# Expert stage of a fused transformer kernel: second products two tiles behind the first, with the high and low parts of the hidden rows in other places

**Trace summary.** The page is one execution under the profiler, slowest core; times in us unless marked ns, Lnnn a source line. Parts: engine busy times, 40 slices in busy tenths (PEclk is TensorE's granted clock), DMA queues, the critical chain, the costliest instruction groups (busy, mean ns, idle before and its releaser), DMA issues.

```text
span 1260.8 us, 36431 instructions
## 1 busy us (share of the span) xinstructions
PE 1024.3 (81%) x13489; PEld 812.8 (64%) x13489; DVE 882.3 (70%) x2484; ACT 879.2 (70%) x1832; POOL 864.5 (69%) x983
## 2 busy tenths in 40 slices
PE   0569899994989349999999999999999998349960
PEld 0445677773445237888888787878878786237850
DVE  5689788886787676666777576666767676448755
ACT  0559899993666347888888787878888788237750
POOL 1170699994576735767767988878888888727771
PEclk9759655555999559999999999999999999569995
DMA  9996000000122100111221222312122221223316
GB/s 226 254 283 150 6 16 16 16 17 9 26 41 45 25 1 14 31 34 28 31 48 31 64 29 40 56 33 59 34 54 40 36 56 34 62 77 96 102 58 200
DMA packets 181538, 78.15 MB, mean 62 GB/s; under 512 B 116137, under 2 KB 177620, under 8 KB 181371
## 3 DMA queue, kind: packets, MB, share of 16 engines
q1 hardware_dynamic: 161563, 61.71, 22.8%
q0 software_dynamic: 4544, 8.67, 2.2%
q10 hardware_dynamic: 15264, 5.51, 1.8%
HBM read 19.54 MB, written 30.47 MB: 40 GB/s over the span
## 4 chain that ended last, share of the span: by engine, by line
PE 46%; POOL 7%; DVE 4%; issue 3%; DMA 1%; ACT 1%; SPq 0%; POOLq 0%; DVEq 0%; ACTq 0%
PE bank L1430 12%; PE bank L1476 6%; PE bank L1462 4%; PE bank L1458 4%; PE bank L1459 4%; PE bank L1460 4%; PE bank L2064 4%; PE bank L1502 3%; PE bank L1447 3%; POOL tokens L1323 2%; PE bank L2077 2%; DVE X L2161 1%; POOL outputs L2183 1%; POOL attention_pl_l L1223 1%; POOL attention_pl_c L1223 1%
## 5 line engine op out<-in xcount | busy, mean ns | idle before, releaser
L1748 DVE TENSOR_REDUCE attention_negmax<-bank 128x2 f16<-128x410 f32 x256 | 137.7, 579 | 151.6 <-PE bank L1447 151.6
L1223 POOL TENSOR_TENSOR attention_pl_l<-attention_probs_l,attention_ph_l 128x512 f16<-128x512 f32 x128 | 148.6, 1161 | 88.2 <-ACT attention_ph_l L1605 86.0
L637 POOL TENSOR_TENSOR attention_probs_l<-attention_probs,attention_probs_h 77x512 f16<-77x512 f32 x128 | 145.5, 1154 | 52.6 <-ACT attention_probs_h L719 48.3
L1223 POOL TENSOR_TENSOR attention_pl_c<-attention_probs_c,attention_ph_c 77x512 f16<-77x512 f32 x128 | 148.0, 1156 | 0.0
L1462 PEld LDWEIGHTS bank<-identh,attention_negmax 128*128 128x128 f16 (+1 forms) x1024 | 83.7, 107 | 56.3 <-issue 1.0
L1430 PE MATMUL bank<-layer_kv,ah 128*128 128x128 f16 x1024 | 108.9, 220 | 11.9 <-PEq L2296 11.8
L1476 PE MATMUL bank<-attention_vh_l,attention_ph_l 128*128 128x65 f16 x512 | 95.8, 195 | 18.3 <-POOL attention_pl_c L1223 18.3
L2183 POOL DMA_INDIRECT outputs<-layer_kv x78 | 78.3, 1004 | 44.5 <-ACT layer_kv L2119 25.0
L1430 PE MATMUL bank<-v1h,layer_kv 128*128 128x256 f16 (+1 forms) x512 | 106.0, 275 | 1.3 <-DVE attention_vl_c L1755 1.3
L1742 DVE SCALAR_TENSOR_TENSOR attention_tl<-bank,attention_th 128x512 f16<-128x512 f32 x128 | 87.8, 686 | 25.6 <-ACT attention_th L1596 25.5
L1605 ACT ACTIVATE attention_probs_l<-bank 128x512 f32<-128x512 f32 x128 | 76.3, 596 | 35.8 <-PE bank L1462 35.0
(11 more groups left out here) (375 smaller groups left out, 4086.9 us busy)
## 6 DMA issues: line engine op xcount, KB each, us to landing
tokens<-blank SPq DMA_DIRECT2D x1, 18360.0 KB, 71.0
layer_kv<-tokens SPq DMA_DIRECT2D x39, 136.0 KB, 2.2
ctx<-outputs SPq DMA_DIRECT2D x8, 512.0 KB, 4.9
X<-in_x SPq DMA_DIRECT2D x4, 512.0 KB, 9.5
attention_pay<-attention_pay SPq DMA_DIRECT2D x8, 256.0 KB, 3.3
out<-X ACTq DMA_DIRECT2D x8, 256.0 KB, 4.6
attention_turned_h<-attention_heads_h SPq DMA_TRANSPOSE x96, 2.4
attention_turned_l<-attention_heads_l SPq DMA_TRANSPOSE x96, 2.4
```

The source lines that it names most:

```text
L637: pool.tensor_tensor(probs_l[:, n % SLOTS], probs[:, n % 2], probs_h[:, n % SLOTS], ALU.subtract).then_inc(p_split, 1)
L1223: last = pool.tensor_tensor(low[:, g % 2], whole[:, g % 2], high[:, g % 2], ALU.subtract)
L1748: last = dve.tensor_reduce(negmax[:, g, 2 * i:2 * i + 2], score[i], AX.X, ALU.max, negate=True)
```

**Old kernel.**

- time, median of 3 runs: 1261.37 us (1261.12 to 1262.2)
- the profiled execution's own time: 1262.52 us
- its span: 1260.8 us
- mean granted clock of TensorE: 0.85
- busy over the span: PE, DVE, ACT, POOL: 81%, 70%, 70%, 69%
- expert stage, 1160 to 1200 us: PE, DVE, ACT, POOL busy: 39.11, 32.13, 31.06, 30.55 us
- granted clock in that stretch: 1.00
- 1225 to 1261 us: PE, DVE, ACT, POOL busy: 0.00, 17.60, 0.00, 7.86 us

**Computes.**

```python
def _L1_ffn_ref(x, Wg, W1, W2, W3):
    gate_out = jnp.einsum('bsd,ed->bse', x, Wg)
    top_v, top_i = jax.lax.top_k(gate_out, K)
    probs = jax.nn.softmax(top_v, axis=-1)
    out = jnp.zeros_like(x)
    for e in range(E):
        w_e = jnp.sum(probs * (top_i == e), axis=-1)
        h1 = jnp.einsum('bsd,hd->bsh', x, W1[e])
        h2 = jnp.einsum('bsd,hd->bsh', x, W2[e])
        g = h1 * jax.nn.sigmoid(h1) * h2
        y = jnp.einsum('bsh,dh->bsd', g, W3[e])
        out = out + y * w_e[..., None]
    return out
...
x = x + jnp.tanh(g_ffn[1]) * _L1_ffn_ref(_layernorm(x, axis=-1), ...)
```

**Patch.** The lag of the second products is 2 tiles instead of 3. On ScalarE the high part of the tile before comes right behind the tanh, ahead of the copy of the transposed rows and of the outputs; that of tile 0 comes ahead of the tanh of tile 1. On VectorE the low part of the tile before comes between `halve` and `hide`; that of tile 0 comes ahead of `halve` of tile 1. No instruction is added or taken away.

```diff
 def experts(m, a, w, bank, keys):
-    LAG = 3
+    LAG = 2
...
         for n in range(TILES + LAG + 1):
+            if n == 1:
+                hidden_high(0)
             if n < TILES:
                 squash(n)
+            if 2 <= n < TILES + 1:
+                hidden_high(n - 1)
             if n + 2 < TILES:
                 channels(n + 2)
             if n >= LAG + 1:
                 copy_out(n - LAG - 1)
-            if 1 <= n < TILES + 1:
-                hidden_high(n - 1)
...
-        for n in range(TILES + 2):
-            if n >= 2:
-                hidden_low(n - 2)
+        for n in range(TILES + 1):
+            if n == 1:
+                hidden_low(0)
             if n < TILES:
                 halve(n)
+            if n >= 2:
+                hidden_low(n - 1)
+            if n < TILES:
                 hide(n)
```

**Outcome.** About level: a run takes 0.18% less time than it did.

The changed kernel takes 1259.67 us (median of 35 runs, 1257.57 to 1263.96) against 1262.04 us for the kernel before on the same chips (36 runs). The ratio is 0.9982, with a 95% interval of 0.9977 to 0.9987: by the ratio a gain of 2.3 us, between 1.6 and 2.9.

A forecast was written before the change was run, and what follows sets the result against it. GpSimd's 78 sends, one after another, were taken to set the end; an output copy 1.4 us earlier moves everything behind it: 1261.4 - 1.4 = 1260.0 us, range 1258.9 to 1261.5.

The forecast's parts named there:

- GpSimd sets the end: Expert stage: GpSimd's 78 sends, 2.62 us for a tile of two, set the end; the other engines need less.
- The first output copy starts 1.38 us earlier: ScalarE, behind the tanh of tile 3, not 4: the copy starts near 1130.69 instead of 1132.07 us, gaining 1.4 us.
- The start of the stage holds nothing back: Tile 0's parts are done near 1125.8 us, before tile 2's first products end; tile 1's banks are free by about 1127.1.
- The low part between the products costs nothing: VectorE: second product delayed 0.7 us, ending about 0.5 us before TensorE wants the banks; the period stays under GpSimd's.
- The pace of the sends stays, and everything behind them moves by the same 1.4 us: GpSimd's sends keep a mean of 1.31 us each; last loads and combination move with them, 1261.4 to 1260.0 us.

The follow-up runs named there:

- second comparison: The changed kernel timed again with no edit, beside the kernel before: 1261.13 us, ratio 0.9976 (0.9966 to 0.9985).
- two more traces of before: The kernel before run twice more with no edit: 1264.15 us, ratio 0.9999 (0.9990 to 1.0008), and 1262.16 us in a single run.

**Why the prediction was right, and the step that failed.**

The change was forecast to bring 1.4 us, ending at 1260.0 us, within 0.2%. It brought 2.3 us (1.6 to 2.9) and ended at 1259.67 us. That the time fits to 0.3 us while the gain was 0.9 us more is in part luck: the forecast started from 1261.4 us, the median of three runs, and the 36 runs beside the changed kernel gave 1262.04. The main cause of the outcome is that GpSimd's 78 sends, one after another, set the end, and that they now begin earlier and take less time: by the mean of the traces (three of before, two of the changed kernel) the first send comes 9.9 instead of 11.2 us after the stage's first tanh, 1.3 us, and the run from first to last send takes 100.1 instead of 100.8 us, 0.7 us. Together 2.0 us, inside the measured interval. What follows the last send is the same to within 0.3 us. A second comparison gave 3.0 us (1.9 to 4.3).

**GpSimd sets the end: held.** With the first send alone held back until the second tile was copied, it came 2.38 us later after the first tanh and the changed kernel got 2.0 us slower. In the changed kernel ScalarE starts its last output copy at 1221.52 us, and GpSimd comes to that tile 7.3 us later, at 1228.83 (before 11.6 us later): the sends are the last to finish.

**The first output copy starts 1.38 us earlier: held, 1.3 us.** The parts: the tanh of tile 3 was put 6.85 us after the first tanh and came 7.16 after it, because TensorE paused 0.48 us in the middle of tile 3's first products, where its program reads the number of the next tile's expert, with nothing that it waited for in the trace (0.17 in the kernel before). The start of the stage holds nothing back, as was said: the second product of tile 1 was put 4.7 us after the first tanh and ended there, about 0.3 us before the first products of tile 3 began. The copy was put 1.48 us behind that tanh and came 1.49 behind it. Against the first trace of before alone the gain in the first send is 1.06 us; two more traces of before start their sends 0.3 to 0.4 us later than that one, which brings it to 1.3. In that first trace TensorE's clock came up earlier, at the first tanh rather than 1.4 us behind it, and the tanh of tile 1 came 0.6 to 0.7 us sooner.

**The low part between the products costs nothing: held but for 0.03 us a tile, which does not reach the end.** It was said that the low part is ready about 0.3 us before the second products and the second product ends about 0.5 us before TensorE wants the banks. In the changed kernel the low part ends at 1136.55 us and the second products begin at 1137.15; the second product ends at 1137.15 and the next first products begin at 1138.09. Both slacks are larger, 0.6 and 0.9 us. One reason: the second product is delayed by 0.5 us and not by 0.7, as it used to start 0.72 us after the first product and now starts 1.21 us after it, with the low part in between. TensorE's tile period went from 2.53 to 2.56 us, still under GpSimd's 2.58, but by little: from the second tile to the 25th each tile's first send starts 1.6 to 2.0 us after its output copy has started, and a send that must wait for its copy starts 1.25 us after it, so the copies were only 0.3 to 0.7 us ahead; in the kernel before this lead grew to 2 us and more. The places matter: with the lag of 2 alone, and both parts where they were, the low part came too late, the period rose to 2.85 us, the run of sends to 108.2 us and the time by 5.5 us.

**The pace of the sends stays, and everything behind them moves by the same 1.4 us: this failed.** The prediction took the mean of 1.31 us a send from first and last as given, and asked only whether the copies come in time. But most sends follow each other by 1.29 us, and the mean is raised by a few long ones of 1.1 to 1.5 us. Each of those starts while VectorE works on a low part, and is held until that is nearly done. The three traces of before have four or five of them each, on the mean 1.56 us in all over the usual 0.98 a send; the two of the changed kernel have three each, 0.85 us in all. The difference is the 0.7 us. With the new places alone and the lag left at 3, the run of sends takes 100.17 us as well, so it comes from the places and not from the lag.

The three traces of before have a first send of 1.31 us, because the low part starts 0.25 us ahead of it (1133.10 and 1133.35). In the middle of the run TensorE's 2.53 us a tile slide against GpSimd's 2.58 by 0.05 us a tile, until a send walks into a low part, is held 0.4 to 0.5 us (1165.90, 1203.69) and the walk begins anew. In the changed kernel it is the second send that meets a low part (1131.21, 1.14 us). After it the two periods nearly agree, and one send of each pair starts 0.5 to 0.7 us ahead of the low part for over 20 tiles; sends meet a low part again only near the end (1215.20, 1219.42). That the slide explains the number of long sends is read from the traces, and no run changed it by itself.

The Trainium skill states on its page "SBUF — State Buffer", section "Who interferes with whom", that a VectorE instruction with two SBUF inputs contends with a GpSimd instruction that reads SBUF, while one with at most one SBUF input, outside the modes that use both ports, does not. A send reads its row numbers from SBUF. The trace agrees: sends are held by the low part (two SBUF inputs), up to 1.50 us instead of 0.98, and not by the two products (one SBUF input each).

What stays open: the 0.3 us between the 2.0 us of the stretches and the measured 2.3, inside the interval, and the 1.0 us to the 3.0 of the second comparison, just inside its wider one. Most of the 0.03 us by which TensorE's period grew lies in the pause in the middle of the first products: over some 30 tiles the two matmuls around it start 0.34 to 0.37 us apart in the three traces of before and 0.38 in the two of the changed kernel. In all eight traces taken together it is longest, 0.42 us, where it begins 0.4 to 0.6 us after the start of a send, and 0.33 to 0.37 where it begins later. Whether the send causes this no run shows.

**What to carry to other kernels.**

Where one engine works off a queue without a gap to the end of a stage, its work's end is its first start plus its run: price a new schedule by when the first piece arrives and by what lengthens single pieces, and let the others' periods be, as long as they stay below that engine's; here 0.02 us a tile were left. Read the durations of that queue one by one, not only their mean; a few long ones point to a neighbour that holds them, and the order of the neighbour's work can take it out of the way. A shorter lag is worth having only if what it consumes is made earlier too.

**What the runs showed of the hardware.**

- GpSimd's indirect DMA to DRAM takes 0.98 us to prepare, and in these traces is held by a VectorE instruction with both inputs in SBUF (128x512, 0.69 us) if that started 0.05 to 0.5 us earlier: in the eight traces it then ends 1.54 to 1.57 us after that instruction's start, wherever in between it began (all but one such send, which began 0.05 us after and kept its 0.98 us, while the VectorE instruction took 0.76).
- The reverse hardly shows: a low part that starts half a microsecond into a send, as at 1158.94 us in the changed kernel, keeps its 0.68 us. Only low parts that start within 0.05 us of a send's start take longer, up to 0.76 us.
- With an unchanged order of work ahead of it, the expert stage started anywhere in a range of 4.7 us over eight traces (first tanh 1119.98 to 1124.67 us), and two traces of the changed kernel alone lie 3.1 us apart. A gain of 2 us can't be read from two spans.
